# Issuing the first weight loads earlier and the later loads later, in a two-layer graph kernel on eight cores

## Chip, cores and metric

The kernel runs on one Trainium2 chip, on all of its 8 cores at once. Each core works on two of the sixteen graphs and exchanges nothing with the others. The metric is the device time of the slowest core, in microseconds (us); lower is better. Profiled executions report, per core, the span from its first to its last instruction.

## What is computed

Each graph has 512 nodes with 256 features, an adjacency matrix of 512 by 512 and a mask. All of it is float32.

```
h = relu(layernorm(x))
weight = adj * exp((h Wq^T + bq) (h Wk^T + bk)^T)
x = x + (weight / rowsum(weight)) (h Wv^T + bv)
h = relu(layernorm(x))
q, k = split(h Wqk);  v = h Wv1
w = mask * rowdot(q, adj (k * mask)) / sqrt(256)
x = x + softmax(w over the nodes) * v
```

## The kernel before

One core has two graphs, `first` and `second`; each is cut into T = 4 tiles of 128 rows. The kernel has no loop over stages: every engine has one program with its own order written out by hand, and the engines meet at semaphores. Matrices for TensorE are split into a high and a low part (`hTh`/`hTl`, `M0h`/`M0l`, `Wvh`/`Wvl`, ...), so that one product is three matmuls; ScalarE writes most high parts and VectorE subtracts to get the low ones.

What happens at the start, which is where the change lies:

- **Loads.** SyncE and ScalarE each issue half of the first graph's `x` as their first instruction (lines 179 and 323; `X_PARTS` are tiles 0 and 1 on ScalarE's queue, 2 and 3 on SyncE's). Each then waits for `const_ready` at 3, which GpSimd reaches after it has written `ones`, `ident` (the identity: a memset and an affine select) and `neg_half`. Then SyncE issues `wq_sb` (line 181) and ScalarE issues `wk_sb` (line 325). SyncE waits for its half of `x` to land (line 182) and issues all other loads one behind the other, with no wait: `wvT_sb`, the second graph's `x`, `wqkT_sb`, `bv_all`, the first graph's transposed adjacency `adjT_in`, and then for each graph the broadcast mask and the adjacency, with `wv1_sb` and the second `adjT_in` between (lines 183 to 193). The stores at the end stand on the same queue.
- **GpSimd** raises `ones_ready` with its first memset (line 238). TensorE waits for that and runs 19 warm-up products of `ones` by `ones` (38 matmuls in the trace, line 848).
- **TensorE** then waits for `wq_landed` and `wk_landed` and makes M0, the product of the two weights (lines 857 to 862), which needs no `x`. It transposes the four normalised tiles of the first graph (line 864), then projects (`project_s`), makes the values (from `Wvh`, `Wvl`), and goes on to the scores.
- **VectorE** takes row statistics: two tiles of SyncE's half, six small instructions, two tiles of ScalarE's half, and again six (lines 547 to 553). Each statistic raises `stats1` by one, so that `stats1` is T = 4 when all four tiles of the first graph have theirs. It normalises three tiles and ScalarE one (line 327). Later in VectorE's queue, in this order: the low part of M0, the low part of `hT`, the low part of `Wv` (line 583), a wait for the second graph's `x` and its four statistics (lines 584 to 589), the low parts of `s` (`sT_low`, lines 591 and 593), `wqkl` (595), the low parts of the values, and `weigh(first, 0)`, which multiplies the exponentials by `adjT_in`.
- **ScalarE**'s queue has, in this order: its tile's normalisation, `M0h`, `hTh`, a wait for `wv_landed` and `Wvh` (lines 333, 334), `sTh`, a wait for `wqk_landed` and `wqkh` (338, 339), then normalisation of the second graph and the values.
- **GpSimd** later adds the value bias `bv_all` to `x_in` (line 247 on), and masks the adjacencies (`mask_adjacency`).

Of the kernel before, what the change touches and what calls it, by code (L numbers as in the profile page):

```python
# [16 lines left out]
DMA = 16  # L17
# [12 lines left out]
def graph_layers_kernel(nc, x, adj, adjT, nodemask, wq_cols, wk, wvT, bv, wqkT, wv1, out):  # L30
    B, N, D = x.shape
    T = N // P
# [10 lines left out]
    adjT_rows = adjT.rearrange("b (p t) i -> b p t i", p=P)  # L43
    out_rows = out.rearrange("b (p t) d -> b p t d", p=P)
    first, second = Graph(0), Graph(1)

    with ExitStack() as ctx:
        def sb(name, shape, dt=F32):
            return ctx.enter_context(nc.sbuf_tensor(name, shape, dt))

        def sem(name):
            return ctx.enter_context(nc.semaphore(name))
# [23 lines left out]
        def score_bank(t):  # L76
            return ps[:, BANK_S[t]]
# [24 lines left out]
        adjT_in = [sb(f"adjT_in{i}", [P, T, N]) for i in range(B)]  # L102
# [26 lines left out]


        x_landed = [[sem(f"x_landed0{part}") for part in "ab"], [sem("x_landed1")]]
        adjT_landed = [sem(f"adjT_landed{i}") for i in range(B)]
        adj_landed = [sem(f"adj_landed{i}") for i in range(B)]
        mask_landed = [sem(f"mask_landed{i}") for i in range(B)]
        wq_landed, wk_landed, wqk_landed = sem("wq_landed"), sem("wk_landed"), sem("wqk_landed")
# [2 lines left out]
        ones_ready, const_ready, v_ones = sem("ones_ready"), sem("const_ready"), sem("v_ones")  # L138
# [8 lines left out]
        stats1, moments1, var1 = sem("stats1"), sem("moments1"), sem("var1")  # L147
# [23 lines left out]
        X_PARTS, HALVES, TILES1 = (slice(0, 2), slice(2, 4)), (1, 0), (2, 3, 0, 1)  # L171
# [5 lines left out]
        @block.sync  # L177
        def _(sp):
            sp.dma_start(x_in[0][:, X_PARTS[1]], x_rows[0][:, X_PARTS[1]]).then_inc(x_landed[0][1], DMA)
            sp.wait_ge(const_ready, 3)  # L180
            sp.dma_start(wq_sb[:], wq_cols).then_inc(wq_landed, DMA)
            sp.wait_ge(x_landed[0][1], DMA)
            sp.dma_start(wvT_sb[:], wvT.rearrange("(p k) d -> p k d", p=P)).then_inc(wv_landed, DMA)
            sp.dma_start(x_in[1][:], x_rows[1]).then_inc(x_landed[1][0], DMA)
            sp.dma_start(wqkT_sb[:], wqkT.rearrange("(p k) d -> p k d", p=P)).then_inc(wqk_landed, DMA)
            sp.dma_start(bv_all[:], bv.rearrange("(a d) -> a d", a=1).to_broadcast([P, D])).then_inc(bv_landed, DMA)
            sp.dma_start(adjT_in[0][:], adjT_rows[0]).then_inc(adjT_landed[0], DMA)
            for i in range(B):
                if i > 0:
                    sp.dma_start(wv1_sb[:], wv1.rearrange("(p k) d -> p k d", p=P)).then_inc(wv1_landed, DMA)  # L190
                    sp.dma_start(adjT_in[i][:], adjT_rows[i]).then_inc(adjT_landed[i], DMA)
                sp.dma_start(mask_all[i][:], nodemask[i:i + 1, :].to_broadcast([P, N])).then_inc(mask_landed[i], DMA)
                sp.dma_start(adj_in[i][:], adj_rows[i]).then_inc(adj_landed[i], DMA)


            stores = 0

            def store(n, tiles):
                sp.dma_start(out_rows[n.number, :, tiles], x1[n.number][:, tiles]).then_inc(stored, DMA)
                return stores + 1  # L200

            for tiles in slice(0, 2), slice(2, 3), slice(3, 4):
                sp.wait_ge(y_by_pool, tiles.stop)
                stores = store(first, tiles)
            for tiles in slice(0, 2), slice(2, 3), slice(3, 4):
                sp.wait_ge(y_by_dve, tiles.stop)
                stores = store(second, tiles)
            sp.wait_ge(stored, stores * DMA)
# [55 lines left out]
        def _(act):  # L264
# [56 lines left out]


            nc.scalar.dma_start(x_in[0][:, X_PARTS[0]], x_rows[0][:, X_PARTS[0]]).then_inc(x_landed[0][0], DMA)
            act.wait_ge(const_ready, 3)
            nc.scalar.dma_start(wk_sb[:], wk).then_inc(wk_landed, DMA)

            normalise1(first, TILES1[3])
# [64 lines left out]
        def _(dve):  # L392
# [66 lines left out]
            def weigh(n, t):  # L459
                dve.wait_ge(exp_ready, n.count(T, t + 1))  # L460
                if t == 0:
                    dve.wait_ge(adjT_landed[n.number], DMA)
                nc.vector.tensor_tensor(score_bank(t), score_bank(t), adjT_in[n.number][:, t], ALU.mult).then_inc(p_ready, 1)  # L463

            def P_low(n, t):
# [81 lines left out]
            for half, part in enumerate(HALVES):  # L547
                tiles = X_PARTS[part]
# [47 lines left out]
            v_low(first, 0)  # L596
            v_low(first, 1)
            weigh(first, 0)
            weigh(first, 1)
            P_low(first, 0)  # L600
            hT_low(second, 0)
            hT_low(second, 1)
            P_low(first, 1)
            weigh(first, 2)
            weigh(first, 3)
            P_low(first, 2)
# [375 lines left out]
```

## Time and profile before

| | us |
|---|---|
| Time, median of 3 runs | 78.69 (78.68 to 78.72) |
| Time of the profiled execution | 79.14 |
| Its span, slowest core (core 2) | 77.4 |
| Spans of the 8 cores | 75.8 to 77.4 |
| Busy on core 2: TensorE matmul / weight load | 72.1 / 64.5 |
| Busy on core 2: VectorE, ScalarE, GpSimd | 57.0, 32.3, 23.8 |
| Moved by DMA | 8.60 MB |

Busy time is the sum of an engine's instructions; the span is wall time from the first to the last instruction of a core. The profile is of one execution, and one core is shown unless another is named. Ends of matmuls are modelled, so neighbouring ones can overlap a little in the listing. A load has two times: when its queue's engine issues it, and when it has landed, which is when its semaphore rises.

### The profile page before, as it was taken

The numbers are of one execution on the slowest core, as the hardware profiler recorded it, in microseconds if no ns is written. First come the engines' busy times: TensorE is split into PE (matmuls) and PEld (weight loads), VectorE is DVE, ScalarE is ACT, GpSimd is POOL, SyncE is SP. The second block draws the span as 40 slices with busy tenths as digits, with TensorE's granted clock in tenths as the row PEclk, the third lists the DMA queues.
The fourth block names the chain that finished last, engine by engine and source line by source line (L and its number), as shares of the span: only waits on it lengthen the run. The fifth ranks groups of instructions, "written<-read, shape, count | busy, mean of one in ns | idle before, by whom it ended". The sixth has DMA issues, their size and how long they took to land.

```text
span 77.4 us, 1237 instructions; the slowest of 8 cores (75.8 to 77.4 us)
## 1 busy us (share of the span) xinstructions
PE 72.1 (93%) x440; PEld 64.5 (83%) x440; DVE 57.0 (74%) x171; ACT 32.3 (42%) x62; POOL 23.8 (31%) x27
## 2 busy tenths in 40 slices
PE   4999399999999999999999999999999999999950
PEld 4998388899888799999978879999889788889940
DVE  0019835997979963999886999498988987984360
ACT  0600148197999736200587977000053152305500
POOL 4003400013599000000569999500420000126500
PEclk9999999999999999999999999999999999999999
DMA  0898996699999993000000000000000000000563
GB/s 0 236 135 194 277 348 73 66 322 350 328 326 373 335 381 136 0 0 8 0 0 0 0 4 0 0 0 0 0 0 8 0 0 0 0 4 0 203 218 121
DMA packets 3030, 8.60 MB, mean 111 GB/s; under 512 B 336, under 2 KB 976, under 8 KB 2512
## 3 DMA queue, kind: packets, MB, share of 16 engines
q1 hardware_dynamic: 2736, 8.00, 34.0%
q10 hardware_dynamic: 288, 0.52, 2.5%
q8 instruction: 3, 0.05, 0.3%
q14 instruction: 3, 0.02, 0.1%
HBM read 7.48 MB, written 1.05 MB: 110 GB/s over the span
## 4 chain that ended last, share of the span: by engine, by line
PE 85%; DMA 9%; POOL 1%; issue 1%; DVE 1%; POOLq 0%
PE ps L671 79%; DMA wq_sb<-wq_cols 9%; PE ps L678 3%; PE ps L689 1%; DVE x L661 1%; POOL ident L242 0%; PE ps L867 0%; POOL ones L238 0%; PE ps L843 0%; PE ps L839 0%; POOL ident L239 0%; PE ps L835 0%; POOLq L242 0%; POOL neg_half L240 0%; POOLq L976 0%
## 5 line engine op out<-in xcount | busy, mean ns | idle before, releaser
L215 POOL TENSOR_TENSOR rstd<-ve,neg_half 128x4 f32<-128x4 f32 x3 | 3.5, 1176 | 25.8 <-DVE ve L407 25.8
L231 POOL TENSOR_TENSOR adj_in<-adj_in,mask_all 128x512 f32<-128x512 f32 x8 | 10.1, 1289 | 1.1 <-DVE xn L427 1.1
L671 PE MATMUL ps<-vh,Ph 128*128 128x258 f32 x32 | 7.9, 282 | 0.0
L671 PE MATMUL ps<-vl,Ph 128*128 128x256 f32 x32 | 7.9, 282 | 0.0
L848 PE MATMUL ps<-ones 128*128 128x128 f32 x38 | 6.6, 355 | 1.0 <-POOL ones L238 1.0
L848 PEld LDWEIGHTS ps<-ones 128*128 128x128 f32 x38 | 6.4, 268 | 1.0 <-POOL ones L238 1.0
L236 POOL TENSOR_TENSOR x<-sv,x 128x256 f32<-128x256 f32 x4 | 3.0, 741 | 13.6 <-ACT sv L319 13.5
L671 PE MATMUL ps<-hTh,sTh 128*128 128x512 f32 x16 | 6.5, 405 | 0.0
L463 DVE TENSOR_TENSOR ps<-ps,adjT_in 128x512 f32<-128x512 f32 x8 | 5.4, 694 | 1.4 <-ACT ps L293 1.4
L671 PE MATMUL ps<-hTl,sTh 128*128 128x512 f32 x16 | 6.3, 397 | 0.0
L394 DVE BATCH_NORM_STATS2 st<-x_in 128x6 f32<-128x256 f32 x8 | 2.9, 415 | 4.5 <-DMA x_in<-x 4.5
L671 PEld LDWEIGHTS ps<-vh,Ph 128*128 128x128 f32 x32 | 6.1, 190 | 0.0
L671 PEld LDWEIGHTS ps<-vl,Ph 128*128 128x128 f32 x32 | 6.0, 188 | 0.0
L671 PE MATMUL ps<-hTh,sTl 128*128 128x512 f32 x16 | 6.0, 396 | 0.0
L485 DVE CUSTOM_DVE_ANT_0 w_products<-ps,adj_in,mask_scaled 128x512 f32<-128x512 f32 x8 | 5.7, 748 | 0.3 <-PE ps L671 0.2
L273 ACT ACTIVATE xn<-x,nmr,rstd 128x256 f32<-128x256 f32 x4 | 2.2, 593 | 8.7 <-DVE nmr L421 8.7
L293 ACT ACTIVATE ps<-ps,e_row 128x512 f32<-128x512 f32 x8 | 5.2, 661 | 1.1 <-PE ps L671 0.9
L267 ACT ACTIVATE xn<-x_in,nmr,rstd 128x256 f32<-128x256 f32 x5 | 2.9, 596 | 6.6 <-DVE nmr L559 6.1
L467 DVE TENSOR_TENSOR Pl<-ps,Ph 128x512 fp32r<-128x512 f32 x8 | 5.4, 684 | 0.2
L222 POOL TENSOR_TENSOR x_in<-x_in,bv_all 128x1024 f32<-128x1024 f32 x2 | 4.8, 2410 | 2.2 <-DVE wqkl L595 2.2
L297 ACT ACTIVATE Ph<-ps 128x512 fp32r<-128x512 f32 x8 | 4.8, 599 | 0.8 <-DVE ps L463 0.8
L288 ACT ACTIVATE vh<-ps 128x512 fp32r<-128x512 f32 x4 | 2.4, 591 | 6.2 <-PE ps L671 6.2
(149 smaller groups left out, 202.0 us busy)
## 6 DMA issues: line engine op xcount, KB each, us to landing
adjT_in<-adjT SPq DMA_DIRECT2D x2, 1024.0 KB, 15.0
adj_in<-adj SPq DMA_DIRECT2D x2, 1024.0 KB, 16.7
x_in<-x SPq DMA_DIRECT2D x1, 512.0 KB, 5.5
wqkT_sb<-wqkT SPq DMA_DIRECT2D x1, 512.0 KB, 6.9
mask_all<-nodemask SPq DMA_DIRECT2D x2, 256.0 KB, 14.5
out<-x SPq DMA_DIRECT2D x2, 256.0 KB, 2.4
out<-x SPq DMA_DIRECT2D x4, 128.0 KB, 2.0
wq_sb<-wq_cols SPq DMA_DIRECT2D x1, 262.0 KB, 7.2
```

The costliest lines, as they stand in the source:

```text
L215: nc.gpsimd.tensor_tensor(rstd[:], ve[:], neg_half[:], ALU.pow).then_inc(rstd_sem, 1)
L222: nc.gpsimd.tensor_tensor(x_in[n.number][:], x_in[n.number][:], bv_all[:].rearrange("p (o d) -> p o d", o=1).to_broadcast([P, T, D]), ALU. ...
L231: nc.gpsimd.tensor_tensor(adj_t, adj_t, mask_all[n.number][:], ALU.mult).then_inc(adjm_ready, 1)
L236: nc.gpsimd.tensor_tensor(x1_t, sv[:, t], x1_t, ALU.add).then_inc(y_by_pool, 1)
L267: nc.scalar.activation(xn[:, t], x_in[n.number][:, t], ACT.Identity, bias=nmr1[:, t:t + 1], scale=rstd1[:, t:t + 1]).then_inc(xn_by_act, 1)
L293: nc.scalar.activation(score_bank(t), score_bank(t), ACT.Exp, bias=e_row[:, t:t + 1]).then_inc(exp_ready, 1)
L297: nc.scalar.activation(Ph[:, t], score_bank(t), ACT.Identity).then_inc(ph_ready, 1)
L463: nc.vector.tensor_tensor(score_bank(t), score_bank(t), adjT_in[n.number][:, t], ALU.mult).then_inc(p_ready, 1)
L467: nc.vector.tensor_tensor(Pl[:, t], score_bank(t), f32(Ph[:, t]), ALU.subtract).then_inc(pl_ready, 1)
L485: nc.vector.tensor_tensor_reduce(out=w_products[:, t], in0=ps[:, BANK_S2[n.number][t]], in1=adj_in[n.number][:, t], scale=mask_scaled[:, n ...
L671: mm = nc.tensor.matmul(out_ap, stationary, moving, start=begins and i == 0, stop=ends and i == len(pairs) - 1)
L848: nc.tensor.matmul(ps[:, BANK_WARM, 0:P], ones[:], ones[:], start=True, stop=True)
```

## The change

`wq_sb` and `wk_sb` are issued when `ones_ready` is 1, no longer when `const_ready` is 3. SyncE's wait ahead of `wvT_sb` and of all that follows it is for `stats1` at T, no longer for the landing of its half of `x`. The first graph's `adjT_in` is loaded in two halves, with a semaphore each, and `bv_all` is issued behind it. VectorE waits for the first half at `weigh(first, 0)` and for the second at `weigh(first, 2)`.

```diff
-        adjT_landed = [sem(f"adjT_landed{i}") for i in range(B)]
+        adjT_landed = [[sem(f"adjT_landed0{part}") for part in "ab"], [sem("adjT_landed1")]]
@@ sync
             sp.dma_start(x_in[0][:, X_PARTS[1]], x_rows[0][:, X_PARTS[1]]).then_inc(x_landed[0][1], DMA)
-            sp.wait_ge(const_ready, 3)
+            sp.wait_ge(ones_ready, 1)
             sp.dma_start(wq_sb[:], wq_cols).then_inc(wq_landed, DMA)
-            sp.wait_ge(x_landed[0][1], DMA)
+            sp.wait_ge(stats1, T)
             sp.dma_start(wvT_sb[:], wvT.rearrange("(p k) d -> p k d", p=P)).then_inc(wv_landed, DMA)
             sp.dma_start(x_in[1][:], x_rows[1]).then_inc(x_landed[1][0], DMA)
             sp.dma_start(wqkT_sb[:], wqkT.rearrange("(p k) d -> p k d", p=P)).then_inc(wqk_landed, DMA)
+            for half, tiles in enumerate(X_PARTS):
+                sp.dma_start(adjT_in[0][:, tiles], adjT_rows[0][:, tiles]).then_inc(adjT_landed[0][half], DMA)
             sp.dma_start(bv_all[:], bv.rearrange("(a d) -> a d", a=1).to_broadcast([P, D])).then_inc(bv_landed, DMA)
-            sp.dma_start(adjT_in[0][:], adjT_rows[0]).then_inc(adjT_landed[0], DMA)
...
-                    sp.dma_start(adjT_in[i][:], adjT_rows[i]).then_inc(adjT_landed[i], DMA)
+                    sp.dma_start(adjT_in[i][:], adjT_rows[i]).then_inc(adjT_landed[i][0], DMA)
@@ scalar
-            act.wait_ge(const_ready, 3)
+            act.wait_ge(ones_ready, 1)
             nc.scalar.dma_start(wk_sb[:], wk).then_inc(wk_landed, DMA)
@@ vector, weigh(n, t)
                 if t == 0:
-                    dve.wait_ge(adjT_landed[n.number], DMA)
+                    dve.wait_ge(adjT_landed[n.number][0], DMA)
+                if n is first and t == 2:
+                    dve.wait_ge(adjT_landed[0][1], DMA)
```

## Rows read from the trace of the kernel before

**Rows 1.** The list of cores: us from first to last instruction, granted clock.

```profile
core 1: 75.8 us, clock 1.000
core 2: 77.4 us, clock 0.998
...
core 5: 76.5 us, clock 1.000
```

**Rows 2.** The chain of waits, core 2, in order of time: start us, us, what.

```profile
1.68 7.23 DMA wq_sb<-wq_cols
...
8.95 2.45 PE ps L671 x12
```

**Rows 3.** The timeline, core 2, 0 to 10 us: start, us, engine, line, what.

```profile
0.74 0.38 SPq L179 DMA_DIRECT2D x_in<-x  x1
...
0.99 6.59 PE L848 MATMUL ps<-ones 128*128 128x128 f32 x38 [0.99 <-POOL ones L238]
...
5.42 0.33 SPq L183 DMA_DIRECT2D wvT_sb<-wvT  x1
5.43 0.75 DVE L394 BATCH_NORM_STATS2 st<-x_in 128x6 f32<-128x256 f32 x2 [4.47 <-DMA x_in<-x]
...
6.83 0.75 DVE L394 BATCH_NORM_STATS2 st<-x_in 128x6 f32<-128x256 f32 x2
...
7.22 0.79 SPq L187 DMA_DIRECT2D adjT_in<-adjT  x1
...
9.43 0.60 ACT L267 ACTIVATE xn<-x_in,nmr,rstd 128x256 f32<-128x256 f32 x1 [6.07 <-DVE nmr L559]
```

**Rows 4.** The timeline's warm-up matmuls on core 1, then on core 5.

```profile
0.99 6.62 PE L848 MATMUL ps<-ones 128*128 128x128 f32 x38 [0.99 <-POOL ones L238]
...
0.99 7.36 PE L848 MATMUL ps<-ones 128*128 128x128 f32 x38 [0.99 <-POOL ones L238]
```

**Rows 5.** The page's transfer rates, core 2, in 40 slices of 1.935 us.

```profile
GB/s 0 236 135 194 277 348 73 66 322 350 328 326 373 335 381 136 0 0 8 0 0 0 0 4 0 0 0 0 0 0 8 0 0 0 0 4 0 203 218 121
```

**Rows 6.** The timeline, core 2, 13 to 45 us: the readers of later loads.

```profile
13.17 0.64 ACT L334 ACTIVATE Wvh<-wvT_sb 128x512 fp32r<-128x512 f32 x1
...
14.37 0.68 DVE L583 TENSOR_TENSOR Wvl<-wvT_sb,Wvh 128x512 fp32r<-128x512 f32 x1
...
14.97 1.40 DVE L394 BATCH_NORM_STATS2 st<-x_in 128x6 f32<-128x256 f32 x4
...
15.82 0.28 PE L671 MATMUL ps<-Wvh,hTh 128*128 128x258 f32 x1
...
16.78 1.06 ACT L339 ACTIVATE wqkh<-wqkT_sb 128x1024 fp32r<-128x1024 f32 x1
...
18.24 0.74 DVE L443 SCALAR_TENSOR_TENSOR sTl<-ps,bias_cols,sTh 128x512 fp32r<-128x512 f32 x1
...
19.43 0.42 PEld L671 LDWEIGHTS ps<-hTh,sTl 128*128 128x128 f32 x2
...
20.28 4.77 POOL L222 TENSOR_TENSOR x_in<-x_in,bv_all 128x1024 f32<-128x1024 f32 x2 [2.16 <-DVE wqkl L595]
...
21.97 1.30 DVE L463 TENSOR_TENSOR ps<-ps,adjT_in 128x512 f32<-128x512 f32 x2 [0.41 <-ACT ps L293]
...
39.44 6.30 POOL L231 TENSOR_TENSOR adj_in<-adj_in,mask_all 128x512 f32<-128x512 f32 x5 [1.05 <-DVE xn L427]
```

**Rows 7.** The page's DMA issues, core 2: KB each, us from issue to landing.

```profile
x_in<-x SPq DMA_DIRECT2D x1, 512.0 KB, 5.5
wqkT_sb<-wqkT SPq DMA_DIRECT2D x1, 512.0 KB, 6.9
...
wvT_sb<-wvT SPq DMA_DIRECT2D x1, 256.0 KB, 4.3
...
bv_all<-bv SPq DMA_DIRECT2D x1, 128.0 KB, 9.2
```

**Rows 8.** The tile view of adjT_in, core 2: its two loads' times to landing.

```profile
DMA to landing us min/median/max: 12.1/15.0/17.8
```

## The prediction, made before the changed kernel was run

> **What bounds the kernel now.** I read the list of cores first. The spans run from 75.8 us (core 1) to 77.4 us (core 2) at a granted clock of 0.998 to 1.000, so the clock is not what separates them, and the time is that of core 2 [rows 1]. The chain of waits of core 2 then shows one wait that isn't TensorE's own work: from 1.68 to 8.91 us it follows the load of wq_sb (7.23 us), and from 8.95 us on it is TensorE nearly without a break [rows 2]. So an edit can only pay ahead of 8.95 us, or cost by opening a hole behind it.
>
> The timeline says what TensorE does meanwhile. Its 38 warm-up matmuls begin at 0.99 us and end at 7.58 us on core 2 (0.99 + 6.59), and then it waits 1.37 us for wq [rows 3]. The other cores show what is left when that wait is gone. On core 1 the warm-ups end at 0.99 + 6.62 = 7.61 us and the span is 75.8 us; on core 5 they take 7.36 us and end at 8.35 us and the span is 76.5 us [rows 1, 4]. Span less end of the warm-ups is 68.2 us on both, (75.8 - 7.61) and (76.5 - 8.35): where weights are not late, the warm-ups decide. On core 2 it is 77.4 - 7.58 = 69.8 us, 1.6 us more, which is the wait of 1.37 us and its first twelve matmuls started one by one behind it. The same 38 matmuls take 6.6 us on one core and 7.4 us on another, with 1.00 granted on both; the end of the warm-ups is therefore not one time but a spread of 0.77 us over the cores.
>
> **The change part by part.** *Weights issued at the ones.* The ones are there by 0.99 us, when the warm-ups start on them, but SyncE is still issuing its half of x, until 0.74 + 0.38 = 1.12 us. So wq goes out at about 1.13 us, where it now goes at 1.68 us: 0.55 us sooner, not the full 0.69 us from the ones [rows 2, 3]. ScalarE's queue is the same to 0.02 us, and wk goes with it. ScalarE's table load moves up also, into idle time. If the transfer takes as long as now, wq lands at 1.13 + 7.23 = 8.36 us, 0.55 us sooner: the smallest gain of this edit if nothing contends.
>
> *Later loads held back to the fourth row statistic.* SyncE now issues wvT at 5.42 us, when x's second half has landed; it will issue after the second pair of statistics, 6.83 + 0.75 = 7.58 us: 2.16 us later [rows 3]. Queued behind this wait on SyncE are wvT, the second x, wqkT, both halves of adjT, bv, and then masks, adj, wv1 and the second adjT: all shift. What it buys is traffic taken off wq. By the row of transfer rates (slices of 1.935 us), core 2 moved 457 KB by 3.87 us, 718 KB by 5.80 us and 1,093 KB by 7.74 us [rows 5]. x, wq and wk together are 512 + 262 + 256 = 1,030 KB. So the bytes up to 7.74 us would already have covered them, had none gone to wvT and x1; wq landed at 8.91 us. Taking these off and starting 0.55 us sooner brings wq to between 7.74 - 0.55 = 7.2 us and 8.36 us. I take about 7.5 us, nearer the lower end, since in these bytes the later loads are the only thing that can have been in the way. On core 2 that is the end of the warm-ups (7.58 us); core 5 keeps 8.35 us.
>
> So the slowest core after the change is one whose warm-ups end late, as core 5: 68.2 + 8.35 = 76.5 us, against 77.4 us, 0.9 us off the profiled execution: 79.14 - 0.9 = 78.24 us. What lies around the span (79.14 - 77.4 = 1.74 us) stays. The runs have a median of 78.69 us, 0.45 us under the profiled one, and I can't see where: if around the span, the whole 0.9 us comes off, 77.79 us; if the slowest core there waits 0.45 us less for wq, only 0.45 us is to be had, 78.24 us. I take the middle: **78.0 us**.
>
> *What the held loads may cost.* In this part all times of core 2 behind 8.95 us are taken 0.75 us sooner (a first matmul at 8.2 us, as on the late cores). wvT is read by ScalarE at 13.17 us for 0.64 us, VectorE's low part ends at 14.37 + 0.68 = 15.05 us, and TensorE's first values matmul starts at 15.82 us. With its 4.3 us wvT lands at 7.58 + 4.3 = 11.9 us; ScalarE reaches it at 12.4 us: no cost. From above: were it to take the 6.9 us of wqkT, which is twice as large, it would land at 14.5 us, both copies would end at 14.5 + 0.64 + 0.68 = 15.8 us against 15.1 us for the matmul, a stall of 0.7 us. I take 0, since its own row is the nearer [rows 6, 7]. The second x is issued right behind wvT, at 7.58 + 0.33 = 7.9 us, and lands 5.5 us later, at 13.4 us; VectorE's four statistics want it at 14.97 - 0.75 = 14.2 us. Cost 0 [rows 3, 6, 7]. wqkT follows at about 8.4 us, + 6.9 = 15.3 us; ScalarE reads it at 16.78 - 0.75 = 16.0 us. Cost 0, with 0.7 us to spare [rows 6, 7]. These landings are upper estimates: after 7.6 us the ring is empty, while now these transfers began behind wq and wk.
>
> *adjT in halves, bv behind it.* adjT now lands 12.1 us after its issue at 7.22 us, at 19.3 us, and VectorE multiplies by it at 21.97 us [rows 3, 6, 8]. Ahead of it lies bv: issued just before 7.22 us and landed 9.2 us later, at about 16 us; in the two slices from 11.6 to 15.5 us, when x, the weights, the second x and wqkT had nearly all moved, core 2 moved only 73 and 66 GB/s, 270 KB in 3.87 us, where slices on either side have 322 to 348 GB/s [rows 5, 7]. adjT now goes ahead of that, which should win back some 2 us, as much as it is issued later. The halves cost one more issue on SyncE (0.4 us, none on the path), and VectorE's added wait stands where it had been served anyway. bv is read at 20.28 us by GpSimd, in an add that nothing needs for 10 us; if it slips 2 us, nothing else does [rows 6]. The masks and adj are read from 39.44 us, and the bulk of the traffic ends in the slice up to 31.0 us: 8 us of slack against a shift of 2.2 us [rows 5, 6]. All of this: 0, between a gain of 0 (no one waits for adjT) and a loss of 0.2 us, if adjT were late by as much as bv is slow.
>
> *x behind its own weights.* Weights that go out 0.55 us sooner may stretch x's landing, 5.43 us on core 2. Between 3.87 and 5.80 us only 135 GB/s moved, so x's tail was already among weights [rows 3, 5]. Bound: no more than the shift, 0.55 us. Then the last normalised tile, ready at 9.43 + 0.60 = 10.03 us, is ready at 10.58 us. The four tiles' transposes stand behind the first twelve matmuls, so not before 7.58 + 2.45 = 10.03 us on core 2, and this tile's is the last of them; on a core whose warm-ups end at 8.35 us nothing is waited for before 10.8 us. I take 0; at most 0.5 us on a core that has 0.7 us to spare [rows 2, 3]. The held loads then slip by the same 0.55 us. The Trainium skill ("DMA: Bandwidth & Descriptors", Queues, rings and completion order) says that each DMA engine serves the rows of its queues in turn, packet by packet. By that rule wk on ScalarE's ring takes turns with what is left of x on SyncE's, and the other way round; were x to wait for half of the 518 KB of weights at that page's limit of about 358 GB/s for a core, its landing, and with it the statistic that frees the later loads, would slip by about 0.7 us, an estimate; the range would be the same, and the held loads that much nearer to their readers. The 135 GB/s of the trace agrees in kind, but doesn't show the turns.
>
> **The rivals.** *The load still ends last.* wq is slow by itself, not because of wvT: pace until 7.74 us was low long before wvT (issued 5.42 us) could move bytes [rows 3, 5]. Against it: the pace rose to 277 GB/s just when wq should have been ending. Then the gain is the sooner issue alone, 0.55 us, less what x takes back: 78.14 us, between 78.1 and 78.5 us.
>
> *The slot was never the point.* Weights issued sooner only wait longer behind x, all eight cores load at once, and the held loads did not contend either; wq lands about 8.9 us on the slowest core again: 78.69 us, no change. For it speaks the low rate of 135 GB/s in the slice where x ends; against it, that 457 KB came in the first slice, so the rings do not stand still [rows 5].
>
> *The held loads arrive too late (slower).* One place: VectorE's four statistics of the second x stand ahead of the low parts of s in its queue. The second of these ends at 18.24 + 0.74 = 18.98 us and TensorE takes it at 19.43 us, so the statistics may start at 14.97 + 0.45 = 15.4 us before the time of today is exceeded [rows 6]. wvT and x1 are 768 KB; issued at 7.58 us and with first bytes 1.3 to 1.6 us later (x: issued 0.74 us, nothing in the first slice up to 1.9 us) [rows 3, 5], they have from 9.1 to 15.6 us, which is 15.4 and the 0.2 us that can be told: it decides once their mean rate falls under 768 / 6.5 = 118 GB/s. At 66 to 73 GB/s, the slowest slices, x1 would come at 9.1 + 11.0 = 20.1 us, 4.5 us slower; at the 135 GB/s of the early slices at 14.8 us, not slower than before; at 110 GB/s at 16.1 us, 0.5 us slower: 79.2 us. Against it: the slices between 7.74 and 11.6 us, which carried just these loads, have 277 and 348 GB/s [rows 5].
>
> *The change does not do what it says*, if SyncE were late at 1.13 us for another reason: excluded, as nothing but x's issue stands ahead.
>
> **How the numbers follow.** The forecast (warm-ups bind, 77.7 to 78.35 us) gets 0.52; the load still last 0.22; no change 0.14; slower 0.12. A difference under 0.2% (0.16 us, so 78.53 to 78.85 us) is what the measurement can't tell from none. Faster: 0.52 plus 0.20 of the second case, 0.72; same: 0.02 + 0.14, less 0.01, 0.15; slower: 0.12 plus that 0.01, 0.13. The range reaches from 77.6 us, the full 0.9 us and 0.2 us for cores whose warm-ups all end early, to 78.7 us, which takes in the second case and about half of the third; 79.2 us is left out.
>
> **What the profile after would show.** SyncE's wq issue at 1.13 us, wvT's at 7.6 us (7.6 to 8.1 us); wq landed by 7.6 us; in the chain of waits of the slowest core the warm-ups, not the load, ahead of the first twelve matmuls, which start between 8.0 and 8.4 us; no wait of VectorE or ScalarE for x, wvT or wqkT behind 12 us. The forecast is wrong if the chain of the slowest core still has a DMA before 9 us, or a new DMA between 12 and 20 us, or x's landing past 6.5 us.

## The result: 79.25 us, slower, and the profile after

The changed kernel takes 79.25 us (79.19 to 79.29, 4 runs) against 78.69 us; the ratio is 1.0078, with an interval of 1.0054 to 1.0103. The forecast was 78.0 us, with a range of 77.6 to 78.7 us. The profiled execution took 79.28 us. (Ratios and medians here and below leave out executions in which a core's granted clock was visibly lower, or which took over 1.5% longer than the fastest of their kernel.)

The list of cores of the changed kernel, which answers to [rows 1]; us from first to last instruction, granted clock:

```profile
core 0: 77.5 us, clock 0.995
core 1: 75.2 us, clock 1.000
core 2: 77.0 us, clock 1.000
core 3: 76.6 us, clock 1.000
core 4: 77.4 us, clock 1.000
...
```

Cores 1, 2 and 3 gained: core 2, the slowest before, went from 77.4 to 77.0 us [rows 1]. The slowest cores are now 0 and 4; before they took 76.4 and 76.1 us. The timeline of core 0 answers to [rows 3, 6]:

```profile
1.00 6.41 PE L851 MATMUL ps<-ones 128*128 128x128 f32 x38 [1.00 <-POOL ones L239]
...
1.18 0.42 SPq L181 DMA_DIRECT2D wq_sb<-wq_cols  x1
...
6.33 0.75 DVE L395 BATCH_NORM_STATS2 st<-x_in 128x6 f32<-128x256 f32 x2 [5.36 <-DMA x_in<-x]
...
7.70 0.61 PE L674 MATMUL ps<-wq_sb 128*128 128x1 f32 x4 [0.30 <-DMA wq_sb<-wq_cols]
...
8.50 0.33 SPq L183 DMA_DIRECT2D wvT_sb<-wvT  x1
...
8.87 0.43 SPq L184 DMA_DIRECT2D x_in<-x  x1
...
13.41 0.63 ACT L335 ACTIVATE Wvh<-wvT_sb 128x512 fp32r<-128x512 f32 x1 [0.96 <-DMA wvT_sb<-wvT]
...
14.07 0.69 DVE L586 TENSOR_TENSOR Wvl<-wvT_sb,Wvh 128x512 fp32r<-128x512 f32 x1 [0.47 <-ACT Wvh L335]
...
15.09 1.41 DVE L395 BATCH_NORM_STATS2 st<-x_in 128x6 f32<-128x256 f32 x4 [0.32 <-DMA x_in<-x]
...
17.24 1.01 POOL L216 TENSOR_TENSOR rstd<-ve,neg_half 128x4 f32<-128x4 f32 x1 [7.14 <-DVE ve L408]
...
21.57 1.10 PE L681 MATMUL ps<-ident,xn 128*128 128x128 f32 x8 [0.28 <-ACT xn L268]
```

The part of the change that was to pay has come: wq is issued at 1.18 us, and TensorE starts on it at 7.70 us, where core 2 started at 8.95 us [rows 2]. The row between shows what pays for it. SyncE's half of x lands only at 6.3 us. So the fourth statistic comes late, SyncE issues wvT at 8.50 and the second x at 8.87 us, wvT lands at 13.4 us, and the second x 6.2 us behind its issue, at 15.07 us. ScalarE waits 0.96 us for wvT before it can write the high part of Wv. VectorE waits 0.47 us for that high part, takes the low part, and then waits 0.32 us more for the second x. At 21.57 us TensorE stands waiting for the second graph's normalised tiles. The chain of waits of core 0 goes the same way, in order of time:

```profile
0.74 5.56 DMA x_in<-x
...
9.21 0.89 POOL rstd L220
10.10 7.11 issue
...
17.24 1.02 POOL rstd L216
...
20.54 0.99 ACT xn L268 x2
...
21.57 1.10 PE ps L681 x8
```

It starts with the load of the first x and arrives at the transposes (L681) with no TensorE piece between; the 7.11 us of "issue" are GpSimd standing at the wait for the second graph's variance (7.14 us in the timeline row at 17.24 us), which VectorE can only make from its late statistics. Before, the chain had wq in front and TensorE behind [rows 2].

The span of the slow cores hangs on those transposes. On the cores of the kernel before they start at 19.89 us (core 1) to 21.52 us (core 2), and span less start is 55.9 us on both. On core 0 of the changed kernel it is 77.5 - 21.57 = 55.9 us; over all cores of these two kernels it is 55.8 to 56.4 us. They follow the second graph's statistics by 6.5 us always (21.52 - 14.97, 21.57 - 15.09), and where no load is late those statistics follow TensorE's first projection by 2.0 us. On core 0 of the changed kernel the projection starts at 12.10 us, so the statistics could have started at 14.12 us; they started at 15.09 us, and that 0.97 us is in the span, all but 0.05 us: span less start of the projection is 65.4 us there, and 64.45 us on core 2 of the kernel before.

The second x is not alone in this. Core 6 of the changed kernel has its second x at 13.7 us, before VectorE gets to it, and yet its statistics come 2.60 us behind its projection, which began at 11.55 us: 0.58 us late by wvT alone.

```profile
12.88 0.63 ACT L335 ACTIVATE Wvh<-wvT_sb 128x512 fp32r<-128x512 f32 x1 [0.99 <-DMA wvT_sb<-wvT]
...
13.54 0.69 DVE L586 TENSOR_TENSOR Wvl<-wvT_sb,Wvh 128x512 fp32r<-128x512 f32 x1 [0.49 <-ACT Wvh L335]
...
14.15 1.40 DVE L395 BATCH_NORM_STATS2 st<-x_in 128x6 f32<-128x256 f32 x4
```

The statistics start 0.60 us behind the start of Wv's low part where x is there. On core 0 that would have been 14.67 us, so wvT took 0.55 us of the 0.97 us and the second x the rest.

x itself is late on one core of each pair (0 and 1, 2 and 3, 4 and 5, 6 and 7). On core 0 of the changed kernel the first statistic starts at 6.33 us, as shown above; on cores 1, 2 and 3:

```profile
3.97 0.75 DVE L395 BATCH_NORM_STATS2 st<-x_in 128x6 f32<-128x256 f32 x2 [3.00 <-DMA x_in<-x]
...
6.71 0.75 DVE L395 BATCH_NORM_STATS2 st<-x_in 128x6 f32<-128x256 f32 x2 [5.75 <-DMA x_in<-x]
...
3.96 0.75 DVE L395 BATCH_NORM_STATS2 st<-x_in 128x6 f32<-128x256 f32 x2 [2.99 <-DMA x_in<-x]
```

In the kernel before, one core of each pair also has x at 3.9 to 4.7 us and the other later, but at 4.7 to 5.4 us. The latest landing has moved by 1.3 us, on core 2 from 5.43 to 6.71 us by the start of the statistic.

And the later loads of such a core start slowly. The table by stage, of core 0 and then of its partner core 1 in the changed kernel (columns: stretch and its us, then busy time of TensorE, its weight loads, VectorE, ScalarE and GpSimd, granted clock, share of the DMA engines, GB/s):

```profile
9.00:10.00 1.00, 1.00 (x7) 0.81 (x6) 0.89 (x4) 0.00 (x0) 0.79 (x1) 1.00 0.00 0
10.00:11.00 1.00, 0.92 (x8) 0.57 (x6) 0.83 (x5) 0.67 (x2) 0.10 (x1) 1.00 0.00 0
...
9.00:10.00 1.00, 1.00 (x11) 0.92 (x9) 0.56 (x2) 0.38 (x1) 0.00 (x0) 1.00 1.00 340
10.00:11.00 1.00, 0.90 (x9) 0.84 (x8) 0.45 (x2) 0.91 (x2) 0.00 (x0) 1.00 1.29 344
```

Core 0 issued wvT at 8.50 us and moved nothing until 11 us, while core 1, which had issued its own at 6.14 us, moved 340 GB/s. The page's rates of core 0, which answer to [rows 5], show the hole:

```profile
GB/s 0 216 215 114 0 16 318 336 421 320 242 349 356 249 269 258 182 21 0 0 0 0 0 4 0 0 0 0 0 0 8 0 0 0 0 4 0 203 215 124
```

### The profile page after: what moved, and what is told of

It reads as the page before. It is cut to its first block, busy times and chain, and to the rows that moved or that the text cites. A ratio compares the mean times of both kernels' runs of the same rounds, so it can differ in the third digit from the quotient of the medians.

```text
span 77.5 us, 1239 instructions; the slowest of 8 cores (75.2 to 77.5 us)
## 1 busy us (share of the span) xinstructions
PE 72.9 (94%) x440; PEld 64.1 (83%) x440; DVE 57.0 (74%) x171; ACT 32.2 (42%) x62; POOL 23.8 (31%) x27
## 4 chain that ended last, share of the span: by engine, by line
PE 69%; issue 10%; DMA 7%; DVE 4%; ACT 4%; POOL 2%; POOLq 0%
PE ps L674 64%; DMA x_in<-x 7%; PE ps L681 4%; ACT xn L268 3%; DVE st L395 2%; POOL rstd L216 1%; ACT vh L289 1%; POOL rstd L220 1%; DVE x L664 1%; DVE ve L408 0%; DVE mom L400 0%; DVE mom L405 0%; DVE nmr L422 0%; PE ps L846 0%; PE ps L842 0%
```

## The experiments

Theory A, formed on these traces: weights that go out at 1.2 us push x back on one core of each pair, which alone costs little; but SyncE's new wait ties the later loads to x, so the second x is then late as well (and wvT, which A did not name). Theory B: holding the loads back is the whole cost. Theory C: the halves of adjT and bv's place. Each kernel was timed in five rounds beside the kernel before (78.69 to 78.71 us in each of the three sets).

**Sooner weights alone.** The kernel before with

```diff
-            sp.wait_ge(const_ready, 3)
+            sp.wait_ge(ones_ready, 1)
...
-            act.wait_ge(const_ready, 3)
+            act.wait_ge(ones_ready, 1)
```

> The kernel before with one edit: wq and wk are issued when the ones are written; all other loads as before. Theory A (weights issued sooner share the memory of a core pair with x, and x lands late on the even core of each pair): SyncE's half of x lands at 5.8 to 6.7 us on the even cores and near 3.9 us on the odd ones, as in the changed kernel; the path over x, statistics and transposes then starts the first projection at about 12.5 us on the slowest core, as on core 2 of the changed kernel, so the time is 78.7 us, within 0.2 us of before, and the second x is not late. Theory B (holding back the later loads is the whole cost and the sooner weights are a gain): x lands as before, 78.1 us.

Measured: 78.52 us, ratio 0.9978 (0.9954 to 1.0002). On the cores where x is late (1, 3, 4, 7 this time, so it isn't always the even one) it landed at 6.0 to 6.3 us, and the second x by 11.9 us. A's landings, and its time within 0.2 us; the late x is real and nearly free by itself. The interval reaches 1.000, so a gain isn't shown either; wq came at 8.6 us on the slowest core (3), where TensorE still waited 1.08 us for it.

**The statistics wait alone.**

```diff
-            sp.wait_ge(x_landed[0][1], DMA)
+            sp.wait_ge(stats1, T)
```

> The kernel before with one edit: SyncE waits for the fourth row statistic instead of x's landing ahead of wvT and what follows. Theory A: x lands as before (3.9 to 5.4 us), wvT goes out at 6.1 to 7.6 us, wq lands up to 1 us sooner on the slowest cores since nothing competes with it, and the second x still lands by 14 us: 78.2 us, faster than before. Theory B: the second x is late for VectorE's statistics, the transposes of the second graph wait for it, 79.2 us.

Measured: 78.29 us, ratio 0.9938 (0.9910 to 0.9965). wq landed by 7.6 us on every core, against 8.9 us before. This half of the change is a gain of 0.4 us, and B is out.

**All of the change but the sooner weights.** The changed kernel with `const_ready` 3 in both places again.

> The changed kernel with the weights issued at const_ready 3 again, all else of the change kept. Theory A: the same as with the statistics wait alone, 78.2 us, since the halves and the order of bv cost nothing. Theory B: 79.2 us, as the changed kernel. Theory C (the halves of adjT ahead of bv cost the time): 79.2 us here while the kernel with the statistics wait alone is at 78.2 us.

Measured: 78.33 us, ratio 0.9951 (0.9932 to 0.9970). The same as with the statistics wait alone, so C is out as well: halves and bv's place are worth nothing that these runs can tell. The second x landed by 13.62 us, just ahead of the statistics at 13.64 us (core 5), 2.10 us behind the projection instead of 2.02.

**All of the change but the statistics wait.** The changed kernel with `sp.wait_ge(x_landed[0][1], DMA)` again.

> The changed kernel with SyncE's wait for its half of x's landing again, sooner weights, halves and bv's place kept. Theory A: as with the sooner weights alone, 78.7 us: x is late on the even cores, but later loads go out 2.2 us sooner than in the changed kernel, and the second x is in time. Theory B: 78.1 us. Theory C: 79.2 us.

Measured: 78.52 us, ratio 0.9973 (0.9943 to 1.0003): as with the sooner weights alone. So each half alone is 0.2 to 0.4 us under 78.7 us (the 0.2 us within the noise), and the two together are 0.4 to 0.6 us over it. The profiled execution is not in the ratio: on its core 7 x landed at 6.9 us and wq only at 10.3 us, TensorE stood idle for 3.29 us, its granted clock was 0.50 to 0.52 from 11 to 14 us, and the time was 82.16 us. That isn't tied to the change: of the 34 executions of the kernel before in this set, two took 80.97 and 84.19 us, each with one core at a lower mean clock.

**The changed kernel, with later loads 1.4 us sooner.**

```diff
-            sp.wait_ge(stats1, T)
+            sp.wait_ge(stats1, T // 2)
```

> The changed kernel with SyncE waiting for two row statistics instead of four: the later loads go out 1.4 us sooner, and x is as late as in the changed kernel (5.7 to 6.6 us on one core of each pair). Theory A (the late x delays the statistic, and that the second x, which lands at 15.1 us behind VectorE's and ScalarE's need for it): the second x lands at about 13.6 us at the latest, no core waits for it, and the time is that of the late first x alone, 78.6 to 78.8 us. Theory B' (the cost is the late first x itself, whatever the later loads do): 79.2 us.

Measured: 78.39 us, ratio 0.9965 (0.9945 to 0.9985), 0.2 us under what A expected. x was as late as ever (6.35 us), the second x landed by 12.9 us, and no core waited for it. This is the test of the cause: with x still late, sooner issue of the later loads (wvT, the second x and the rest together) takes away the whole loss. The timeline of this kernel's core 7, the slowest:

```profile
6.38 0.75 DVE L395 BATCH_NORM_STATS2 st<-x_in 128x6 f32<-128x256 f32 x2 [5.41 <-DMA x_in<-x]
...
7.53 0.43 SPq L184 DMA_DIRECT2D x_in<-x  x1
...
14.19 1.40 DVE L395 BATCH_NORM_STATS2 st<-x_in 128x6 f32<-128x256 f32 x4
```

The second x is issued at 7.53 instead of 8.87 us, and the statistics at 14.19 us have no wait in brackets.

**The changed kernel again.**

> The changed kernel itself, beside the others on this chip: 79.2 us by every theory; if it is under 79.0 us, the sizes of the differences to the other runs are to be read with that.

Measured: 79.09 us, ratio 1.0058 (1.0032 to 1.0084). The second x landed at 14.67 us on its slowest core (1).

**Only the second x taken out of the wait.**

```diff
+            sp.wait_ge(x_landed[0][1], DMA)
+            sp.dma_start(x_in[1][:], x_rows[1]).then_inc(x_landed[1][0], DMA)
             sp.wait_ge(stats1, T)
             sp.dma_start(wvT_sb[:], ...)
-            sp.dma_start(x_in[1][:], x_rows[1]).then_inc(x_landed[1][0], DMA)
```

> The changed kernel with one load moved: the second x is issued when SyncE's half of the first has landed; wvT, wqkT, adjT and the rest stay behind the four statistics. Theory A (of the loads held back it is the second x whose lateness costs the time): it is issued at 6.3 us on the late cores and lands by 11.5 us, no core waits for it, and the time is 78.4 to 78.6 us. Rival I (wvT or wqkT late is as bad: ScalarE waited 0.96 us for wvT and 0.35 us for wqkT on core 0 of the changed kernel): 79.0 us or more.

Measured: ratio 1.0007 (0.9977 to 1.0037), about the time of the kernel before; the executions in it spread from 78.46 to 79.34 us, and two at 79.70 and 79.75 us with every core's clock above 0.99 are not in it. The second x landed by 10.3 us and nobody waited for it; ScalarE waited 0.40 us for wvT on core 0 and 0.30 us on core 5. It gives back the loss in part or in most, less than A expected, and not as much as issuing everything sooner. That fits wvT's share on core 0 and 6 of the changed kernel, but doesn't show it: in the profiled execution, one of the fast ones (78.55 us), the statistics came 2.0 us behind the projection on every core, so wvT cost nothing there.

**Weights later still.** The statistics wait, and wq and wk behind one more memset of GpSimd:

```diff
+            nc.gpsimd.memset(delay[:], 0.0).then_inc(late, 1)
...
-            sp.wait_ge(const_ready, 3)
+            sp.wait_ge(late, 1)
```

> The kernel before with SyncE's wait for the fourth row statistic, and wq and wk issued later still: behind one more memset of GpSimd (128x512, not in the kernel), at about 2.2 us instead of 1.68 us. Theory A (the sooner the weights go out, the later x lands on one core of each pair: 5.7 to 6.6 us when issued at 1.2 us, 4.7 to 5.4 us when issued at 1.7 us): x's latest landing falls again, to about 4.5 us, wq lands by 7.4 to 8.0 us, still about under the end of the warm-ups, so the time is 78.3 us, 0.1 us either way. Rival F (one core of a pair gets x late whenever both ask at once, whatever follows): x's latest landing stays near 5 us, and wq lands 0.5 us later: 78.4 to 78.6 us.

Measured: 78.22 us, ratio 0.9932 (0.9911 to 0.9953). They went out at 2.14 us, and x's latest landing was 4.87 us, against 4.96 us with the statistics wait alone and weights at 1.68 us. So the effect has an end: F is right that the other core of a pair gets x near 4.9 us in any case, and A's line does not go on below that. F's time (78.4 to 78.6 us) did not come. Weights issued at 1.2 instead of 1.7 us move the latest landing by 1.3 us; at 1.7 instead of 2.1 us, by 0.1 us.

**Fewer warm-ups, with the statistics wait.** `WARM_UPS = 15` for 19.

> The kernel before with SyncE's wait for the fourth row statistic, and 15 warm-up products instead of 19. With 19, wq and wk have landed by 7.0 to 7.8 us on every core of that kernel, and the slowest core starts its first matmul when its warm-ups end at 8.4 us. Theory A (the warm-ups bind there): with eight matmuls fewer they end 0.9 us sooner or more, the first matmul starts at wq's landing, 7.6 us at the latest, and the time falls by 0.4 us to 77.9 us. Rival D (the statistics of x, not the warm-ups, come next): the transposes wait for x's last tile, at about 4.6 us behind x's landing at 5.0 us, so only 0.1 to 0.2 us is won, 78.15 us. Rival E (fewer warm-ups leave the array at its lower clock for longer, and the real matmuls pay): 78.3 us or more.

Measured: 77.93 us, ratio 0.9903 (0.9878 to 0.9928), the fastest kernel of this study, 0.76 us under before. D's 78.15 us and E's 78.3 us are out. It shows that the warm-ups were the floor with 19 of them: now the chain of waits of the slowest core (7) has a load ahead of the first twelve matmuls.

```profile
1.68 6.03 DMA wq_sb<-wq_cols
7.70 0.04 issue
7.75 2.45 PE ps L671 x12
```

**Fewer warm-ups alone.** The kernel before with 15.

> The kernel before with 15 warm-up products instead of 19, nothing else. Theory A (two things end last in the kernel before: wq on some cores, because the later loads compete with it, and the warm-ups on others): the slowest core keeps its late wq, 8.5 to 8.9 us, so the time falls little, 78.5 us or above. Theory G (the warm-ups alone were the limit, and the statistics wait did nothing for the run with 15): 77.9 us, as with both edits.

Measured: ratio 0.9994 (0.9961 to 1.0027) over those executions in which the clock held, so G's 77.9 us is out. In six of twelve it did not (in none of the 35 of the kernel before beside it did a single core's clock fall), and they took 80.3 to 80.7 us, each with one or two cores at a mean granted clock of 0.973 to 0.978. The profiled one is of these. Its core 4, by stage (columns as above):

```profile
8.00:9.00 1.00, 0.61 (x5) 0.61 (x6) 0.48 (x3) 0.41 (x1) 0.00 (x0) 0.99 1.11 406
9.00:10.00 1.00, 1.00 (x3) 0.82 (x4) 0.00 (x0) 0.00 (x0) 0.00 (x0) 0.50 1.06 328
10.00:11.00 1.00, 1.00 (x3) 0.75 (x3) 0.00 (x0) 0.16 (x1) 0.00 (x0) 0.50 0.47 132
```

The warm-ups ended at 6.78 us, wq came at 8.38 us, TensorE stood idle for 1.61 us, and just after it had started again the granted clock fell from 1.00 to 0.50 (2.4 to 1.2 GHz). Its first eight matmuls of 257 columns took 3.66 us, where they take 1.98 us elsewhere. With the statistics wait, wq comes by 7.7 us and all six executions held the clock. The idle alone doesn't explain the fall: the changed kernel with 15 warm-ups, further below, stood idle for 1.61, 1.73 and 1.75 us on three cores of its profiled execution, at a granted clock of 1.00, and none of its twelve executions is of this kind. What decides between them stays open.

**Sooner weights, two statistics, fewer warm-ups.**

> The changed kernel with SyncE's wait for two statistics instead of four and with 15 warm-up products. Theory A: with 19 warm-ups this kernel had wq by 7.7 us, a first x of up to 6.3 us and a second x in time. With fewer warm-ups the first x is next: its last tile reaches TensorE about 4.6 us behind its landing, at 10.9 us, which is 78.2 us; faster only if x lands before 6 us. Rival H (the sooner weights pay once the warm-ups are out of the way): 77.8 us, not slower than the kernel with weights at the identity, the statistics wait and 15 warm-ups (77.93 us).

Measured: 78.62 us, ratio 0.9990 (0.9972 to 1.0008), against 77.93 us with weights at the identity, and no less than the 78.39 us of the same kernel with 19. The late x (6.73 us on the slowest core) is no longer hidden once the warm-ups are out of the way: H is out, and A's time was 0.4 us too low. In the chain of waits of that core the path over x reaches ScalarE so:

```profile
0.74 5.99 DMA x_in<-x
...
10.76 0.60 ACT xn L268
11.35 0.28 ACT M0h L331
```

ScalarE's tile of the first graph stands ahead of M0's high part in its queue, so a late x delays M0 as well as the transposes, which neither the prediction nor A had counted. First projection less landing of x is 5.8 us here (12.53 - 6.73), and 5.8 us on core 2 of the changed kernel (12.48 - 6.69).

**The changed kernel with fewer warm-ups.**

> The changed kernel with 15 warm-up products. Theory A (the second x is late on one core of each pair, far behind the warm-ups): the time is that of the changed kernel, 79.1 us, within 0.15 us. Rival: if the start of TensorE mattered at all there, it falls by up to 0.8 us, as it did for the kernel with the statistics wait alone.

Measured: 79.15 us, ratio 1.0057 (1.0030 to 1.0083): no different from 79.09 us. The second x landed at 15.27 us on the slowest core (1). TensorE's start does not matter there at all.

The latest landing over the eight cores, in the profiled execution of each (us), with the start of the second graph's transposes on the slowest core:

| kernel | median time | first x | wq | second x | transposes |
|---|---|---|---|---|---|
| before | 78.69 | 5.4 | 8.9 | 11.6 | 21.5 |
| changed | 79.25 | 6.7 | 8.1 | 15.1 | 21.6 |
| weights at the ones only | 78.52 | 6.3 | 8.6 | 11.9 | 21.2 |
| statistics wait only | 78.29 | 5.0 | 7.6 | 13.3 | 20.7 |
| both, two statistics | 78.39 | 6.4 | 7.7 | 12.9 | 20.7 |
| statistics wait, 15 warm-ups | 77.93 | 5.1 | 7.7 | 13.1 | 20.3 |

## Why the prediction was wrong

- **What bounds the kernel** was right as far as it went: wq on the slowest cores, the warm-ups on the others. (The first twelve matmuls don't add to core 2's wait, though: from the first of them to the transposes it is 2.29 us on core 2 and on core 0 alike. The 0.2 us comes from counting the others from the modelled end of the warm-ups, 0.16 us behind the start of the next matmul.) It missed that x, by way of the second graph, was no further away. I took TensorE behind 8.95 us to be nearly without a break, and the timeline of the kernel before has this for core 2:

```profile
21.45 0.88 PEld L678 LDWEIGHTS ps<-ident,xn 128*128 128x128 f32 x8 [0.20 <-ACT xn L267]
```

  TensorE's weight loads for the transposes were already waiting on the chain behind the second x's statistics, though its matmuls were not yet. The slack that I gave those statistics, 0.45 us by way of the low parts of s, was the wrong reader's: 0.97 us late on core 0 of the changed kernel cost all but 0.05 us.
- **wq sooner**: the holding back was right, the sooner issue gave nothing. Issued at 1.18 us (forecast 1.13), wq landed at 6.4 to 8.1 us; the forecast was about 7.5 us and by 7.6 us at the latest. The statistics wait alone takes the latest wq from 8.9 to 7.6 us, the sooner issue alone to 8.6 us, and both together to 8.1 us (7.7 us in the second profile of the changed kernel). The 78.29 us of the statistics wait alone is the 0.4 us that I had as the lower of two readings of the 0.45 us between the profiled execution and the median.
- **x behind its own weights** is the step that failed. I bounded the slip by the shift of the issue, 0.55 us; on the latest core it was 1.3 us, from 5.4 to 6.7 us, which is past the 6.5 us that I had named as a sign of being wrong. Only one core of each pair was hit. The bound had no ground: the experiments show 0.5 us of issue moving the landing by 1.3 us. Nor was it free: on core 0 the first projection came 4.40 us behind TensorE's first weight matmul (12.10 - 7.70), against 4.00 us on core 2 of the kernel before (12.95 - 8.95). I also looked at core 2 alone, where the rates of two cores of a pair side by side would have shown one of them at 154 and the other at 342 GB/s between 2 and 3 us (cores 1 and 0).
- **The held loads**, put at a cost of 0, cost 0.97 us on core 0; this term fell with the one above. The mechanism and the place were named, as the slower rival (VectorE's statistics of the second x), and given 0.12. Its sizes were off three times over. The issue was put at 7.9 us and came at 8.87; the transfer at 5.5 us and took 6.2; and the slack was 0.45 us too generous. The sum was 13.4 us against 15.07 us. The rival's rate was not what failed: the first bytes were put at 9.1 us and came after 11 us, and from there the 768 KB moved at over 180 GB/s, above the 118 GB/s named. The core's own ring was empty, as said, but nothing landed the sooner for it. wvT was put at 11.9 us and landed at 13.4 us, which alone took 0.55 us.
- **adjT and bv**: right, nothing.
- The two edits were priced one by one, each cost at 0. They act in series on one chain, weights to x to statistics to wvT and the second x, and alone neither reaches the end of its slack. Together they do: -0.2 us and -0.4 us make +0.4 to +0.6 us.
- The Trainium skill ("DMA: Bandwidth & Descriptors", Queues, rings and completion order) was drawn on for the turns that rings take, with an estimate of 0.7 us for x; measured were 1.3 us. The rule concerns the rings of one core. The Trainium skill ("HBM Reference", Specifications (TRN2)) says of the two cores of a pair that "with both cores streaming, each gets about the 358 GB/s share"; here the shares were not even when both asked (143 against 307 GB/s between 2 and 3 us on cores 0 and 1 of the changed kernel; 0 against 340 GB/s between 9 and 10 us, with core 0's loads issued at 8.50 and 8.87 us), and the measurement decides. That the partner is what holds a core back fits all pairs here but was not shown by an experiment: all cores run one program, and no run took the partner's traffic away.

## What to carry to other kernels

Where a transfer is moved, look at all cores, and in pairs: in the changed kernel the cores whose time counts are those whose x came second, and a load issued half a microsecond sooner can cost the load ahead of it more than that. When an edit moves a wait onto a later event, price it with the event as late as the rest of the edit makes it. And warm-ups and the load that they cover are one setting: removing warm-ups paid 0.4 us with wq at 7.7 us, cost 1.6 us or more in half the executions with wq at 8.4 us, and changed nothing in the changed kernel, where late loads decide.

## What was not expected of the hardware

- Of two cores of a pair that issue the same load at the same time, one has its half of x at 3.7 to 4.1 us in nearly every profile, the other 0.8 to 1.3 us later, or 1.7 to 2.8 us later in most pairs with weights close behind (0.8 to 3.1 us over all of them). Which of the two it is changes from run to run.
- A core that issued loads 2.4 us behind its partner moved nothing for 2.5 us (8.50 to 11 us), with the partner at 340 GB/s; the partner itself had issued at 6.14 us and moved 213 GB/s between 7 and 8 us.
- An idle of 1.61 us after 5.8 us of warm-ups was followed by three microseconds at a granted clock of 0.50; idles of 1.37 us after 6.6 us of warm-ups [rows 3] and of 1.75 us after 5.2 us (the changed kernel with 15, core 1) were not.
